# Reordering slots, gates and row scatters, and joining two score banks, in a convolution-attention-experts kernel

## The diff under test

Four edits are made together.

- VectorE: in images 1 and 2 `set_slots(i - 1)` and `set_gates(i - 1)` stand behind the maximum of tile 3 instead of tile 0.
- PE and VectorE: the two 128x512 tensors of bank_a become the halves of one 128x1024 tensor. PE waits once per tile, for `A[0]`, makes the two matmuls and raises one semaphore; VectorE takes one maximum over 1024 columns. The counters of `A[1]` no longer count scores.
- `row_max2`, with two maxima per tile, becomes `row_max` with one, and the negation is a multiplication by -1 instead of a maximum over two.
- GpSimd: of the 16 scatters of an image, those behind heads 0 to 3 go. Behind heads 4 to 7 are the first four, in the stretch of the scores by key the next four, and eight lie in the weighing of the next image, one behind each tile.

```diff
-        row_max2 = sb("row_max2", [P, TILES, 2])
+        row_max = sb("row_max", [P, TILES])
...
-        bank_a = [psum(f"bank_a{h}", [P, 512]) for h in range(2)]
+        both_a = psum("bank_a", [P, N])
+        bank_a = [both_a[:, h * HALF:(h + 1) * HALF] for h in range(2)]
...
-                return [("qk", i, 0), ("v", i, 0)] + [("scores", i, n) for n in range(TILES)] + [("rows", i, 0)]
+                return [("qk", i, 0), ("v", i, 0)] + [("scores", i, n) for n in range(TILES)] * (h == 0) + [("rows", i, 0)]
...
                 if n == 0:
                     pe.wait_ge(stack_step, i * STACK_STEPS + (STACK_STEPS + 1))
-                for h in range(2):
-                    pe.wait_ge(A[h].drained, A[h].before(i, "scores", n))
-                    mm(bank_a[h][:, :], q_stack[0:STACK, n * P:(n + 1) * P],
-                       k_stack[0:STACK, h * HALF:(h + 1) * HALF]).then_inc(A[h].filled, 1)
+                    pe.wait_ge(A[1].drained, A[1].after(i, "v"))
+                pe.wait_ge(A[0].drained, A[0].before(i, "scores", n))
+                for h in range(2):
+                    last = mm(bank_a[h][:, :], q_stack[0:STACK, n * P:(n + 1) * P], k_stack[0:STACK, h * HALF:(h + 1) * HALF])
+                last.then_inc(A[0].filled, 1)
...
-            def row_max(i, n):
-                for h in range(2):
-                    dve.wait_ge(A[h].filled, A[h].full(i, "scores", n))
-                    V.reduce_max(row_max2[:, n, h:h + 1], bank_a[h][:, :], AX_X).then_inc(A[h].drained, 1)
+            def keep_max(i, n):
+                dve.wait_ge(A[0].filled, A[0].full(i, "scores", n))
+                V.reduce_max(row_max[:, n:n + 1], both_a[:, :], AX_X).then_inc(A[0].drained, 1)
...
-                step(V.tensor_reduce(neg_max[:], maxima, AX_X, ALU.max, negate=True), max_step, s0, 1)
+                step(V.tensor_scalar(neg_max[:], row_max[:], -1.0, None, ALU.mult), max_step, s0, 1)
...
                 low_head_values(i, 0)
                 beside(0)
-                if not first and not last:
-                    set_slots(i - 1)
-                    set_gates(i - 1)
                 low_head_values(i, 1)
...
                 beside(3)
+                if not first and not last:
+                    set_slots(i - 1)
+                    set_gates(i - 1)
                 beside(4)
...
-                for n, which in ((1, None), (3, 0), (6, 1), (7, None)):
+                for n in range(TILES):
                     if i >= 2:
                         pool.wait_ge(den_ready, i * TILES + n + 1)
-                        k = 2 * TILES - 4 + (1, 3, 6, 7).index(n)
-                        scatter_rows(i - 2, range(k, k + 1))
-                    if which is not None:
-                        rstds(i, which)
+                        scatter_rows(i - 2, range(TILES + n, TILES + n + 1))
+                    if n in (3, 6):
+                        rstds(i, n // 6)
                 for hd in range(HEADS):
                     pool.wait_ge(vh_high, i * HEADS + hd + 1)
                     if i == IMAGES - 1:
                         scatter_rows(i - 1, range(2 * hd, 2 * hd + 2))
-                    elif i >= 1:
-                        scatter_rows(i - 1, range(hd, hd + 1))
+                    elif i >= 1 and hd >= 4:
+                        scatter_rows(i - 1, range(hd - 4, hd - 3))
...
-                        k = HEADS + m // 2
+                        k = 4 + m // 2
                         scatter_rows(i - 1, range(k, k + 1))
```

More of the change, by code:

```diff
@@ L969, in keep_v @@
                                            op0=ALU.mult, op1=ALU.add).then_inc(A[h].drained, 1)
-            def row_max(i, n):
-                for h in range(2):
-                    dve.wait_ge(A[h].filled, A[h].full(i, "scores", n))
-                    V.reduce_max(row_max2[:, n, h:h + 1], bank_a[h][:, :], AX_X).then_inc(A[h].drained, 1)
+            def keep_max(i, n):
+                dve.wait_ge(A[0].filled, A[0].full(i, "scores", n))
+                V.reduce_max(row_max[:, n:n + 1], both_a[:, :], AX_X).then_inc(A[0].drained, 1)
             def negate_max(i):
                 s0 = i * MAX_STEPS
-                for h in range(2):
[L979 to L983, removed]
-                step(V.tensor_reduce(neg_max[:], maxima, AX_X, ALU.max, negate=True), max_step, s0, 1)
+                if i == 0:
+                    for s in S:
+                        dve.wait_ge(s.drained, s.after(0, "first", K - 1))
+                else:
+                    dve.wait_ge(A[0].drained, A[0].after(i, "scores", TILES - 1))
+                step(V.tensor_scalar(neg_max[:], row_max[:], -1.0, None, ALU.mult), max_step, s0, 1)
                 step(V.tensor_copy(neg_max_hi[:], neg_max[:]), max_step, s0, 2)
@@ L1273, in beside @@
                     if not last:
-                        row_max(i + 1, n)
+                        keep_max(i + 1, n)
                 low_head_values(i, 0)
                 beside(0)
-                if not first and not last:
-                    set_slots(i - 1)
-                    set_gates(i - 1)
                 low_head_values(i, 1)
@@ L1338, in first_row_max @@
                 dve.wait_ge(s.filled, s.full(0, "first", n // 2))
-                V.reduce_max(row_max2[:, n, 0:1], bank_s[n % 2][:, :], AX_X).then_inc(s.drained, 1)
+                V.reduce_max(row_max[:, n:n + 1], bank_s[n % 2][:, :], AX_X).then_inc(s.drained, 1)
             def keep_first_v():
```

## The computation

```
# 1 convolutional attention, per image, n = 1024 positions
q = Wq x + bq; k = Wk x + bk; v = Wv x + bv          # q, k: 16 rows
x = gamma * v softmax(q k / 4)^T + x
# 2 linear attention on tokens t (n x 128), 8 heads
h = LN(t) @ qkv_w + qkv_b -> q, v per head
attn = q @ lunchbox * scale;  res = attn * v
t = t + concat(res) @ proj_w + proj_b
# 3 mixture of 8 experts, the best 2 for each token
gates = softmax(LN(t) @ router_w^T), best two, renormalised
t = t + sum_e gates_e * (silu(LN(t) w1_e) * (LN(t) w3_e)) w2_e
```

## The kernel as it stood

| | |
|---|---|
| median of 3 runs | 496.3 us (495.47 to 496.72) |
| profiled execution, its own time | 500.98 us |
| its span, first to last instruction | 499.1 us |
| mean granted TensorE clock | 0.918 |
| PE / PEld busy | 435.9 / 376.7 us |
| DVE / ACT / POOL busy | 311.6 / 197.3 / 157.8 us |

### Its profile

How to read it: one execution, slowest core, us unless ns; L and a number is a source line. 1 busy time by engine, 2 the same in 40 slices (tenths; PEclk the granted TensorE clock), 3 DMA queues, 4 the chain that set the end, 5 groups by cost and what they waited for, 6 DMA issues and landing times.

```text
span 499.1 us, 9154 instructions
## 1 busy us (share of the span) xinstructions
PE 435.9 (87%) x2833; PEld 376.7 (75%) x2833; DVE 311.6 (62%) x858; ACT 197.3 (40%) x386; POOL 157.8 (32%) x163
## 2 busy tenths in 40 slices
PE   5989899998799998999969969988778899999925
PEld 2568677996578985769857969887678799999813
DVE  6855887468755678576784965764443355555525
ACT  4061534515117434038125524653333344444403
POOL 1021000100313430324323854356455534444410
PEclk9599999999789998599996997999898899999965
DMA  6090000100000200000202111123222222222159
GB/s 215 0 305 6 1 1 0 44 2 0 23 11 18 71 11 1 22 16 26 90 11 87 47 38 29 43 78 92 67 60 60 62 63 66 62 63 65 48 164 353
DMA packets 23621, 30.20 MB, mean 61 GB/s; under 512 B 5074, under 2 KB 16978, under 8 KB 23448
## 3 DMA queue, kind: packets, MB, share of 16 engines
q1 hardware_dynamic: 19256, 20.63, 13.7%
q0 software_dynamic: 4320, 8.99, 5.3%
HBM read 17.44 MB, written 12.16 MB: 59 GB/s over the span
## 4 chain that ended last, share of the span: by engine, by line
PE 64%; DVE 19%; issue 7%; ACT 5%; DMA 2%; another core or an unknown queue 1%; SPq 0%; POOL 0%; DVEq 0%; POOLq 0%; ACTq 0%
PE bank_c L392 27%; PE bank_s L392 22%; PE bank_a L392 5%; PE bank_c L590 4%; DVE values_sb L1041 2%; DVE ln_sb L1013 2%; ACT probs_sb L802 1%; DVE probs_sb L1422 1%; DVE row_max_sb L974 1%; DMA probs_sb<-y_dram 1%; PE bank_a L569 1%; DVE lnT_lo_sb L1210 1%; DVE qk_sum_sb L1215 1%; DVE t_sb L998 1%
## 5 line engine op out<-in xcount | busy, mean ns | idle before, releaser
L1447 POOL DMA_INDIRECT xs_dram<-ln_rows_sb,slots_sb x64 | 67.5, 1055 | 98.7 <-ACT values_sb L845 44.6
L1493 POOL DMA_INDIRECT y_dram<-probs_sb x71 | 68.1, 959 | 85.9 <-ACT probs_sb L912 82.7
L845 ACT ACTIVATE values_sb<-bank_s,g_head_sb 128x1024 fp32r<-128x1024 f32 x32 | 35.3, 1115 | 79.8 <-PE bank_s L392 62.4
L392 PE MATMUL bank_c<-v_ext_sb,probs_sb 128*128 128x129 f32 x512 | 61.4, 275 | 1.8 <-DVE t_sb L998 1.6
L392 PEld LDWEIGHTS bank_c<-v_ext_sb,probs_sb 128*128 128x128 f32 x512 | 59.4, 191 | 3.0 <-DVE t_sb L998 1.2
L392 PE MATMUL bank_c<-values_sb,wp_hi_sb 128*128 128x256 f32 x256 | 58.6, 306 | 0.0
L392 PE MATMUL bank_s<-probs_sb,lnT_hi_sb 128*128 x142 | 53.1, 374 | 1.8 <-issue 1.1
L392 PEld LDWEIGHTS bank_c<-values_sb,wp_hi_sb 128*128 128x128 f32 x256 | 45.8, 205 | 6.4 <-issue 4.9
L1439 POOL TENSOR_TENSOR rstd_sb<-var_eps_sb,minus_half_sb 128x4 f32<-128x4 f32 x16 | 16.5, 1030 | 103.2 <-DVE var_eps_sb L1007 103.2
L392 PE MATMUL bank_s<-w_rest_sb,lnT_hi_sb 128*128 x142 | 46.8, 330 | 0.0
L392 PE MATMUL bank_s<-probs_sb,lnT_lo_sb 128*128 x142 | 46.8, 329 | 0.0
(11 more groups left out here) (197 smaller groups left out, 898.0 us busy)
## 6 DMA issues: line engine op xcount, KB each, us to landing
probs_sb<-xs_dram SPq DMA_DIRECT2D x71, 66.0 KB
probs_sb<-y_dram SPq DMA_DIRECT2D x16, 256.0 KB, 6.7
w_rest_sb<-in_w_dram SPq DMA_DIRECT2D x1, 2728.0 KB, 13.9
xc_sb<-in_x_dram SPq DMA_DIRECT2D x4, 512.0 KB, 3.6
y_dram<-probs_sb POOLq DMA_INDIRECT x71
xs_dram<-ln_rows_sb,slots_sb POOLq DMA_INDIRECT x64
xs_dram<-pads_sb SPq DMA_DIRECT2D x1, 528.0 KB, 7.4
xs_dram<-pads_sb SPq DMA_DIRECT2D x8, 66.0 KB
```

What stands on the lines that cost most here:

```text
L392: return nc.tensor.matmul(bank, lhsT, rhs, start=start, stop=stop)
L845: nc.scalar.activation(vh_hi[:, hd % RING, :], bank_s[hd % 2][:, :], ACT.Copy, scale=g_head[:, hd:hd + 1]).then_inc(vh_high, 1)
L1447: G.indirect_dma_start(xs_dram, bass.IndirectOffsetOnAxis(ap=slots[:, i, k:k + 1], axis=0), ln2x(i)[:, k // TILES, k % TILES, :], None).th ...
L1493: G.indirect_dma_start(y_dram, bass.IndirectOffsetOnAxis(ap=x_rows[k][:, C:C + 1].bitcast(I32), axis=0), y_rows[k], None).then_inc(scatter ...
```

## Measured

The edit saved 1.5% of the run time.

The changed kernel takes 489.77 us (median of 4 runs, 487.59 to 495.21) against 496.44 us (median of 4, 495.47 to 496.72), a ratio of 0.985 with a 95% interval of 0.981 to 0.990. That is 6.7 us faster. Forecast were 485.0 us in a range of 481.5 to 492.5: the direction is right and the time is in the range, but the gain is 59% of the 11.3 us forecast. The profiled execution went from 500.98 to 488.81 us, by 12.2 us. So the profile gained what was worked out from it, within 1.5 us, and the median gained half of that. Both need an explanation.

The account below looks back on a forecast made before the run. PE, busy 87% of 499.1 us, was held by waits for VectorE and stretches at 1.2 GHz. Terms -5.25 - 9.26 + 0.40 + 0.45 = -13.66 us gave 487.3 (profiled execution) or 482.6 (median); middle 485.0, range 481.5 to 492.5.

Parts of the forecast that it names:

- The stalls: PE's waits before head 3's product in images 1 and 2, behind slots and gates, go: 5.25 us gained.
- The clock, cause: In the head stages of images 1 and 2, PE's stall makes the clock fall to 1.2 GHz behind it.
- only the stalls go: Rival for the head stages: the clock falls anyway or elsewhere, so only the waits are saved; 491.9 us, chance 0.15.
- The clock, size: Full clock from head 3's product to the maxima's transposes gives back 4.63 us per image, 9.26 us in all.
- The forecast's two cases: Median runs have the profiled execution's falls in the head stages, giving 482.6 us, or one fewer, giving 487.3 us.
- Slots and gates behind tile 3: Their new place delays PE before tile 5's scores by 0.2 us in each of two images, 0.4 us lost.
- The joint maximum: One 1.22 us maximum per tile; tile 7's makes PE's transposes 0.15 us later, 0.45 us over three; negation costs nothing.
- The scatters: New places on GpSimd cost nothing; image 3's root fits by 0.4 us, or is once 2 us late.
- The joint bank as the bound: Rival: PE waits for whole maxima before the scores of tiles 1 to 7; slower, 503.6 us, chance 0.04.
- No change by a moved stall: Rival: slots and gates hold PE as long behind tile 3 as behind tile 0; 496.8 us, chance 0.04.

Follow-up runs that it names:

- e2: Kernel before with only the scatters moved to their new places; 498.12 us against 496.02, ratio 0.995.
- e3: Kernel before with only the joint score bank, one maximum over 1024 columns and the multiplied negation; 502.72 us against 496.02, no ratio.
- e11: Kernel before, unchanged, profiled once more; 500.66 us in one run, no ratio.
- e5: Changed kernel with two unused VectorE reductions behind tile 0's maximum in images 0 to 2, a 2.7 us stall; 508.92 us against 494.89 before.
- e7: Changed kernel with two banks and two maxima, slots behind tile 3's maximum, gates behind tile 6's; 490.60 us against 494.89 before, ratio 0.988.
- e0: Changed kernel run again, unaltered, beside the single edits; 492.57 us against 496.02 before, ratio 0.991.
- e1: Kernel before with only slots and gates moved behind tile 3's maximum; 493.47 us against 496.02, ratio 0.984.
- e4: Changed kernel with two score banks and two maxima instead of the joint one; 487.98 us against 494.89 before, ratio 0.983.
- e8: Changed kernel, but PE may fill the first half of tile 0's scores early; 486.09 us against 493.41 before, ratio 0.988.
- e9: Changed kernel run a third time, unaltered; 487.59 us against 493.41 before, ratio 0.990.
- e10: Changed kernel with two banks and two maxima, run a second time; 487.63 us against 493.41 before, ratio 0.989.

## Afterwards

### Why the prediction was right, and where its size was off

**The stalls.** Forecast 5.25 us, measured (5.00 - 2.39) + (5.03 - 2.37) = 5.27 us. Right; and no profile with slots and gates in a later place and no stall added has this wait of PE.

**The clock, cause.** Right. All eight stages with the stall of slots and gates (before, e2, e3, e11, images 1 and 2) had 1.2 GHz behind it, one of them (e2, image 2) from a fall that began ahead of it, and so had images 0 and 1 of e5; of the sixteen stages of images 1 and 2 in kernels with slots and gates behind tile 3 (e7: gates behind tile 6) and no stall added (changed, e0, e1, e4, e7, e8, e9, e10) one had any between head 3's product and the transposes, from a fall that began ahead (e4, image 2). The rival "only the stalls go" is out as a mechanism in the profiled executions; the next point has what is known of the others.

**The clock, size.** This is the term of the sum that was mis-sized: "Equal work then gives back 22.93 - 18.30 = 4.63 us per image, 9.26 us in all". It is exact for the profile it was read from: the two stages together fell from 70.45 to 56.88 us, by 13.6 us where the sum was 13.66 with image 0's share. But 4.63 us is the price of the longest of three lengths; the others cost 1.64 and 3.11 us. Two equal readings in one execution were taken for the price of the thing. For the medians the term is what remains: 6.7 us measured, less 5.27 for the stalls, plus 1.1 for the small losses below, leaves 2.5 us for both falls and whatever other falls came and went. Taken the same way, e9 leaves 1.7 us and e0 nothing. The forecast's two cases (all falls in all runs, or one fewer) were 9.26 and 4.63.

The clock of the other executions says how much smaller. The forecast took away two falls of 10.24 us, 20.5 us at 1.2 GHz; between the first two profiles the difference is 22.4 us. Between the means of all executions it is 74.5 - 66.9 = 7.6 us beside e0 and 70.6 - 62.2 = 8.4 us beside e9, an estimated 3.4 and 3.8 us of time at 0.45 us each. With the stalls and the small losses that makes 7.6 and 8.0 us, and the means of these executions differ by 5.5 and 7.1 us. The two profiles of the kernel before, 500.98 and 500.66 us at clocks of 0.918 and 0.916, are among its longer ones: 11 of its 51 other executions with a recorded clock have 0.918 or less. Whether the missing part is shorter falls or stalls without a fall is not shown, since the record has only the mean clock of these executions. One took 490.15 us with 57.6 us at 1.2 GHz, less than in most of the changed kernel's.

**The range.** That the time lies inside it is in part luck. The forecast proper was 481.5 to 488.5 us; the measured 489.77 lies above that, in the stretch that was added to take in the rival at 491.9 us.

**Falls elsewhere.** They were left out of the sum and move single runs by several microseconds: one early in image 0 cost 31.61 - 28.01 = 3.6 us in e0. They come with both kernels.

**Slots and gates behind tile 3.** Forecast 0.2 us of waiting before tile 5's scores, measured 0.16 and 0.17 us.

**The joint maximum.** One takes 1.22 us, as forecast. Tile 7's late start was to cost 0.15 us; image 0 shows 18.38 - 18.30 = 0.08. The negation was costed at nothing and takes 0.39 us instead of 0.17 in images 1 and 2; as the cast behind it takes 0.17 instead of 0.30 us, the two together are 0.10 us longer. Together the stages of images 1 and 2 are 28.45 - 27.93 = 0.52 us above a clean one, image 0's 0.08: 1.1 us where 0.85 was forecast.

**The scatters.** Nearly nothing, as forecast, though not for the reason given alone: no root where scatters were added stood behind one, but VectorE was up to 1.9 us late beside them; in image 3 that was caught up, in image 2 some 0.3 us of it was not. **The joint bank as the bound:** out, e3 shows no such waits. **No change by a moved stall:** out, 0.16 us.

### What to carry to other kernels

A stall on PE can cost more than its length: look at the granted clock behind it, and compare equal work in a pass that has the stall and one that doesn't. But what the fall costs is a matter of the single execution; two readings from one profile don't make a price, and a forecast for the median should ask how the profiled execution's mean clock compares with that of the others. Moving work that nobody waits for into an idle stretch of nearly its size cost 0.2 us of waiting here, and where versions differ by tenths of a microsecond, take the one with the shorter stage in the profile, since the time won't tell.

### What the runs showed of the hardware

The same 11 instructions at the same place brought falls of 3.4, 6.8 and 10.2 us at 1.2 GHz, for 1.64, 3.11 and 4.63 us. A gap of PE of 1.26 us brought none in two stages; one of 2.48 to 2.74 us brought one in all nine profiled stages that can be judged, though the mean clocks of some other executions leave little room for falls. Scatters that follow each other without a pause go with late starts of VectorE, of 0.3 to 1.9 us, and in e1 of ScalarE too, in which these engines wait for nothing that the profile names; what holds them wasn't tried.

Some small VectorE instructions from SBUF to SBUF end only with a scatter on GpSimd that runs beside them. The negation `TENSOR_SCALAR` of 128x8 that starts at 144.64 us, inside the scatter from 144.11 to 145.06, takes 0.39 us and ends at 145.03; in image 0, without scatters, it takes 0.17. In the kernel before, the cast in the same place meets the scatter:
```profile
150.91 0.96 POOL L1447 DMA_INDIRECT xs_dram<-ln_rows_sb,slots_sb  x1 [4.95 <-ACT values_sb L845]
...
151.34 0.17 DVE L984 TENSOR_REDUCE neg_max_sb<-row_max_sb 128x8 f32<-128x16 f32 x1
151.54 0.30 DVE L985 CAST neg_max_hi_sb<-neg_max_sb 128x8 fp32r<-128x8 f32 x1
```
It ends with the scatter as well (151.84 and 151.87), while the reduction inside the same scatter keeps its 0.17 us. The Trainium skill's "GPSIMD Engine Reference", section "1. Specifications", says that GpSimd shares its SBUF interfaces with VectorE, with contention for instructions in a two-port mode or with two SBUF inputs. All three instructions have one input; that two were held and the reduction was not would fit a two-port mode of the two, which no trace here shows. So replacing the reduction over two columns by a multiplication made a 0.17 us step into one of 0.39 us on the chain. But the scatter then no longer holds the cast: from the start of the negation to the end of `max_cols` it takes 0.88 us (image 1) instead of 0.78, so 0.10 us is lost, and 0.65 us in image 0, where no scatter runs.
